# Stage two of a macaron block: both halves of the hidden layer in one 512-column product, their sums on GpSimd

## What was changed

In stage two the products of the high weights with the high and with the low activations, two matmuls of 256 columns, become one of 512 columns: `hhi` and `hlo` now lie side by side, and the result goes to the two halves of a PSUM bank. The low weights' product still goes to the first half. VectorE adds half the bias to each half and multiplies by the gate in one operation, into SBUF. GpSimd adds the halves into `facc`, two adds an expert, then the last expert's bias term, which VectorE now computes before expert 4 instead of before expert 0. The fold takes `facc` and the two halves of expert 6 as three products for each 128 tokens. Stage one keeps its arithmetic.

```diff
--- before.py
+++ after.py
@@ -67,6 +67,7 @@
 DMA_CASTS = (0, 1)
 DPOW_AT = NPAIR - 1
 CASTS_AHEAD_OF = 7
+SUMS = NE - 2 + 2 * (NE - 2)
 
 
 def macaron(nc, x, experts, attn_weights, params, identity, decay_shapes, out, gate_rows):
@@ -146,8 +147,11 @@
         gT = sb("gT", [NE, SEQ])
         gbc = sb("gbc", [P, NE, SEQ])
         hF = sb("hF", [P, NF, PAIR * SEQ])
-        hhi = sb("hhi", [P, NH, PAIR * SEQ], F32R)
-        hlo = sb("hlo", [P, NH, PAIR * SEQ], F32R)
+        hsplit = sb("hsplit", [P, NH, 2, PAIR * SEQ], F32R)
+        hhi, hlo = hsplit[:, :, 0, :], hsplit[:, :, 1, :]
+        half_b2 = sb("half_b2", [P, NE])
+        weighted_halves = sb("weighted_halves", [P, 2, 2, SEQ])
+        end_term = sb("end_term", [P, SEQ])
         end_gated = sb("end_gated", [P, SEQ])
         half_gate = sb("half_gate", [P, TL])
         neg_xc = sb("neg_xc", [P, TL, P])
@@ -433,12 +437,16 @@
                     up_high(k, p, i)
                     up_low(k, p, i)
 
+            def halves(e):
+
+                return down_ps[e % 4][:, :].rearrange("p (h s) -> p h s", h=2)
+
             def down(k, p):
                 e = p // PPE
                 if p % PPE == 0:
 
                     if e >= 4:
-                        pe.wait_ge(sum_done, (NE - 2) * k + e - 3)
+                        pe.wait_ge(*((sum_done, e - 3), (gate_done, NE - 1 + e - 3))[k])
                     if e == 2:
 
                         pe.wait_ge(gT_done, k + 1)
@@ -462,11 +470,22 @@
                     for i in range(PAIR):
                         d = (p % PPE) * PAIR + i
                         cols = slice(i * SEQ, (i + 1) * SEQ)
-                        pe.matmul(dst, w2lo[:, e, tile(d)], hhi[:, slot(k, p), cols], start=(d == 0), stop=False)
-                        pe.matmul(dst, w2hi[:, e, tile(d)], hhi[:, slot(k, p), cols], start=False, stop=False)
-                        if i == 0:
-                            pe.wait_ge(*lo_of(k, p))
-                        last = pe.matmul(dst, w2hi[:, e, tile(d)], hlo[:, slot(k, p), cols], start=False, stop=(d == DQ - 1))
+                        if k == 0:
+                            pe.matmul(dst, w2lo[:, e, tile(d)], hhi[:, slot(k, p), cols], start=(d == 0), stop=False)
+                            pe.matmul(dst, w2hi[:, e, tile(d)], hhi[:, slot(k, p), cols], start=False, stop=False)
+                            if i == 0:
+                                pe.wait_ge(*lo_of(k, p))
+                            last = pe.matmul(dst, w2hi[:, e, tile(d)], hlo[:, slot(k, p), cols],
+                                             start=False, stop=(d == DQ - 1))
+                        else:
+                            if d:
+                                pe.matmul(dst, w2lo[:, e, tile(d)], hhi[:, slot(k, p), cols], start=False, stop=False)
+                            if i == 0:
+                                pe.wait_ge(*lo_of(k, p))
+                            last = pe.matmul(halves(e), w2hi[:, e, tile(d)], hsplit[:, slot(k, p), :, cols],
+                                             start=(d == 0), stop=(d == DQ - 1))
+                            if d == 0:
+                                pe.matmul(dst, w2lo[:, e, tile(d)], hhi[:, slot(k, p), cols], start=False, stop=False)
                 last.then_inc(down_ready, 1)
 
             def logits(k):
@@ -499,7 +518,7 @@
             def end_rows(t, ds):
 
                 if t == 1:
-                    pe.wait_ge(sum_done, NE - 2 + NE - 4)
+                    pe.wait_ge(gate_done, NE - 1 + NE - 4)
                     pe.wait_ge(relu_done, PAIR * PHASES * NPAIR)
                 for d in ds:
                     cols = slice((d % PAIR) * SEQ + t * P, (d % PAIR) * SEQ + (t + 1) * P)
@@ -511,8 +530,13 @@
             def end_fold():
 
                 for n, t in enumerate(ORDER):
-                    pe.wait_ge(end_sum_done, TL + n + 1)
-                    pe.matmul(fold_ps[t], facc[:, tile(t)], half_ident[:, :], start=True, stop=True).then_inc(fold_ready, 1)
+                    if n == 0:
+                        pe.wait_ge(sum_done, SUMS)
+                    pe.wait_ge(gate_done, NE - 1 + NE - 2 + n + 1)
+                    pe.matmul(fold_ps[t], facc[:, tile(t)], half_ident[:, :], start=True, stop=False)
+                    for h in range(2):
+                        last = pe.matmul(fold_ps[t], weighted_halves[:, 0, h, tile(t)], half_ident[:, :], start=False, stop=(h == 1))
+                    last.then_inc(fold_ready, 1)
 
             def retrieval():
                 for n, (s, t) in enumerate(RETRIEVED):
@@ -765,6 +789,7 @@
                     dve.wait_ge(uT_done[t], k + 1)
                 dve.tensor_scalar(ub[:, :], uT[:, :], bvo[:, 0:1], None, ALU.add).then_inc(ub_done, 1)
                 if k == 0:
+                    dve.tensor_scalar(half_b2[:, :], pcol[:, COL_B2:COL_B2 + NE], 0.5, None, ALU.mult)
                     dve.tensor_scalar(neg_out_scale[:, :], pcol[:, COL_OSCALE:COL_OSCALE + 1], -1.0, None, ALU.mult
                                       ).then_inc(neg_out_scale_done, 1)
                     decay_logit()
@@ -835,17 +860,27 @@
                 dve.wait_ge(down_ready, NPAIR * k + PPE * (e + 1))
                 if e % (NE // GATE_HALVES) == 0:
                     dve.wait_ge(gbc_in[e * GATE_HALVES // NE], 16 * (k + 1))
-                dve.scalar_tensor_tensor(out=gated[e % 4], in0=down_ps[e % 4][:, 0:SEQ],
-                                         scalar=pcol[:, COL_B2 + e:COL_B2 + e + 1], in1=gbc[:, e, :],
-                                         op0=ALU.add, op1=ALU.mult).then_inc(gate_done, 1)
-
-            def add(k, e):
-
-                dve.wait_ge(gate_done, (NE - 1) * k + e + 1)
+                if k == 0:
+                    dve.scalar_tensor_tensor(out=gated[e % 4], in0=down_ps[e % 4][:, 0:SEQ],
+                                             scalar=pcol[:, COL_B2 + e:COL_B2 + e + 1], in1=gbc[:, e, :],
+                                             op0=ALU.add, op1=ALU.mult).then_inc(gate_done, 1)
+                    return
+                if e >= 2:
+                    dve.wait_ge(sum_done, NE - 2 + 1 + 2 * (e - 2))
+                both = down_ps[e % 4][:, :].rearrange("p (h s) -> p h s", h=2)
+                for tokens in (slice(0, SEQ),) if e < NE - 2 else (tile(1), tile(0)):
+                    n = tokens.stop - tokens.start
+                    dve.scalar_tensor_tensor(out=weighted_halves[:, e % 2, :, tokens], in0=both[:, :, tokens],
+                                             scalar=half_b2[:, e:e + 1], in1=gbc[:, e, tokens].unsqueeze(1).to_broadcast([P, 2, n]),
+                                             op0=ALU.add, op1=ALU.mult).then_inc(gate_done, 1)
+
+            def add(e):
+
+                dve.wait_ge(gate_done, e + 1)
                 if e == 0:
-                    dve.wait_ge((facc_set, end_bias_done)[k], 1)
+                    dve.wait_ge(facc_set, 1)
                 if e >= 1:
-                    dve.wait_ge(sum_done, (NE - 2) * k + e)
+                    dve.wait_ge(sum_done, e)
                 if e < NE - 2:
                     dve.tensor_tensor(facc[:, :], gated[e % 4], facc[:, :], ALU.add).then_inc(sum_done, 1)
                 else:
@@ -857,7 +892,7 @@
             def end_bias():
                 e = NE - 1
                 dve.wait_ge(gbc_in[GATE_HALVES - 1], 16 * PHASES)
-                dve.scalar_tensor_tensor(out=facc[:, :], in0=gbc[:, e, :], scalar=pcol[:, COL_B2 + e:COL_B2 + e + 1], in1=zF[:, :],
+                dve.scalar_tensor_tensor(out=end_term[:, :], in0=gbc[:, e, :], scalar=pcol[:, COL_B2 + e:COL_B2 + e + 1], in1=zF[:, :],
                                          op0=ALU.mult, op1=ALU.add).then_inc(end_bias_done, 1)
                 dve.wait_ge(gts_done, PHASES)
                 dve.tensor_scalar(half_gate[:, :], gts[:, :, e], 0.5, None, ALU.mult).then_inc(half_gate_done, 1)
@@ -950,17 +985,18 @@
                         lo(k, p)
                     for e in range(NE - 2):
                         if p == GATE_AT[e]:
-                            if k and e == 0:
+                            if k and e == NE // GATE_HALVES:
                                 end_bias()
                             gate(k, e)
-                            if e < NE - 3:
-                                add(k, e)
+                            if k == 0 and e < NE - 3:
+                                add(e)
                     if k and p == 0:
                         gate_norm(k)
-                add(k, NE - 3)
+                if k == 0:
+                    add(NE - 3)
                 gate(k, NE - 2)
-                add(k, NE - 2)
-                if k == 0:
+                if k == 0:
+                    add(NE - 2)
                     finish()
                     retrieval()
             last_rows()
@@ -1027,6 +1063,18 @@
                 pool.wait_ge(sq_done[t], 1)
```

(12 more changed lines are left out.)

## The program it belongs to

```python
# x: (8, 256, 128); 8 experts, hidden 512
x = x + 0.5 * ffn(layernorm(x))       # stage one
x = x + retrieval(layernorm(x))       # decayed, causal, linear
x = x + 0.5 * ffn(layernorm(x))       # stage two

def ffn(x):
    x = x + softmax(q @ k.T * scale) @ v @ Wo + bo
    gates = softmax(x @ Wg + bg)                                  # (b, s, 8)
    hmid = relu(einsum('bsh,ehd->bsed', x, W1) + b1)
    eout = einsum('bsed,edh->bseh', hmid, W2) + b2
    return x + einsum('bse,bseh->bsh', gates, eout)
```

## Where the time went without the edit

| | |
|---|---|
| time, median of 3 runs | 79.01 us (78.31 to 79.24) |
| the profiled execution's own time | 78.94 us |
| its span on the slowest core | 77.2 us |
| busy TensorE / weight loads | 71.5 / 65.4 us |
| busy VectorE / ScalarE / GpSimd | 53.7 / 53.3 / 27.1 us |
| TensorE waits for `hlo`, from 50 us on | 0.7 us in 2 waits |
| GpSimd busy from 45 us on | 0.00 us |

### Its profile

The page is one execution under the profiler, slowest core; times in us unless marked ns, Lnnn a source line. Parts: engine busy times, 40 slices in busy tenths (PEclk is TensorE's granted clock), DMA queues, the critical chain, the costliest instruction groups (busy, mean ns, idle before and its releaser), DMA issues.

```text
span 77.2 us, 1586 instructions; the slowest of 8 cores (75.4 to 77.2 us)
## 1 busy us (share of the span) xinstructions
PE 71.5 (93%) x531; PEld 65.4 (85%) x531; DVE 53.7 (70%) x144; ACT 53.3 (69%) x139; POOL 27.1 (35%) x39
## 2 busy tenths in 40 slices
PE   5999889999999999989989999899999999998870
PEld 2388779889999999978979988899999998995860
DVE  1454687660398699999687666768586829999960
ACT  1743835999999999997076355199999999872000
POOL 6220030699999995794451910000000000000000
PEclk9999999999999999999999999999999999999998
DMA  0969999998128939700000000000024910000002
GB/s 4 143 160 214 236 355 276 350 312 318 42 23 225 358 88 306 195 6 0 0 0 0 0 0 0 8 0 0 4 98 183 225 47 0 0 0 4 0 0 68
DMA packets 3207, 8.20 MB, mean 106 GB/s; under 512 B 496, under 2 KB 1408, under 8 KB 3200
## 3 DMA queue, kind: packets, MB, share of 16 engines
q1 hardware_dynamic: 2480, 6.90, 31.9%
q0 software_dynamic: 288, 1.05, 5.1%
q10 hardware_dynamic: 432, 0.16, 1.0%
HBM read 7.96 MB, written 0.15 MB: 105 GB/s over the span
## 4 chain that ended last, share of the span: by engine, by line
PE 55%; DVE 15%; DMA 11%; issue 9%; ACT 5%; SPq 0%; DVEq 0%; ACTq 0%
DMA gbc<-gate_rows 10%; PE up_ps L402 7%; PE down_ps L453 6%; DVE down_ps L838 5%; PE up_ps L531 4%; PE down_ps L469 4%; DVE hlo L808 3%; PE up_ps L415 3%; PE down_ps L339 3%; PE up_ps L416 3%; PE up_ps L421 3%; PE up_ps L309 3%; PE down_ps L465 3%; PE down_ps L466 2%; ACT hF L630 2%
## 5 line engine op out<-in xcount | busy, mean ns | idle before, releaser
L980 POOL TENSOR_TENSOR wlo<-wraw,whi 128x512 fp32r<-128x512 f32 (+1 forms) x16 | 19.6, 1254 | 4.0 <-ACT whi L569 3.0
L630 ACT ACTIVATE hF<-up_ps,pcol 128x256 f32<-128x256 f32 x42 | 17.3, 475 | 3.5 <-PE up_ps L402 2.6
L415 PE MATMUL up_ps<-zhi,wlo 128*128 128x256 f32 x54 | 15.9, 295 | 0.0
L469 PE MATMUL down_ps<-hlo,whi 128*128 128x256 f32 x50 | 14.5, 290 | 1.1 <-DVE hlo L808 0.9
L416 PE MATMUL up_ps<-zhi,whi 128*128 128x256 f32 x54 | 15.1, 279 | 0.0
L421 PE MATMUL up_ps<-zlo,whi 128*128 128x256 f32 x54 | 15.0, 278 | 0.0
L465 PE MATMUL down_ps<-hhi,wlo 128*128 128x256 f32 x50 | 14.1, 283 | 0.2 <-DVE facc L850 0.2
L466 PE MATMUL down_ps<-hhi,whi 128*128 128x256 f32 x50 | 14.0, 280 | 0.0
L808 DVE TENSOR_TENSOR hlo<-hF,hhi 128x512 fp32r<-128x512 f32 x14 | 9.7, 689 | 3.0 <-ACT hhi L637 1.4
L469 PEld LDWEIGHTS down_ps<-hlo,whi 128*128 128x128 f32 x50 | 9.4, 188 | 1.9 <-DVE hlo L808 1.9
L415 PEld LDWEIGHTS up_ps<-zhi,wlo 128*128 128x128 f32 x54 | 10.2, 188 | 0.2
(11 more groups left out here) (165 smaller groups left out, 125.4 us busy)
## 6 DMA issues: line engine op xcount, KB each, us to landing
wraw<-experts SPq DMA_DIRECT2D x8, 512.0 KB, 10.8
gbc<-gate_rows SPq DMA_DIRECT2D x4, 512.0 KB, 6.0
whi<-experts POOLq DMA_DIRECT2D x2, 512.0 KB, 5.3
shp<-decay_shapes SPq DMA_DIRECT2D x1, 192.0 KB, 6.5
wattn<-attn_weights SPq DMA_DIRECT2D x1, 132.0 KB, 4.9
wattn<-attn_weights SPq DMA_DIRECT2D x1, 128.0 KB, 3.9
xs<-x_rows SPq DMA_DIRECT2D x1, 64.0 KB, 2.1
xs<-x_rows ACTq DMA_DIRECT2D x1, 64.0 KB, 2.3
```

The source lines that it names most:

```text
L415: pe.matmul(dst, w1lo[:, e, tile(d)], zhi[:, :], start=True, stop=False)
L469: last = pe.matmul(dst, w2hi[:, e, tile(d)], hlo[:, slot(k, p), cols], start=False, stop=(d == DQ - 1))
L630: act.activation(h, up, ACT.Relu, bias=pcol[:, COL_B1 + n:COL_B1 + n + 1]).then_inc(relu_done, 1)
L980: pool.tensor_tensor(wlo[:, e, n, cols], wraw[:, e, n, cols], whi[:, e, n, cols].bitcast(F32), ALU.subtract).then_inc((w1lo_done, w2lo_don ...
```

## Measured

The edit cost 3.6% of the run time.

The changed kernel took 81.67 us (median of 4, 81.52 to 82.9) against 78.78 us before: a ratio of 1.0361, 95% interval 1.0275 to 1.0447, so slower by about 2.8 us. The prediction was 79.5 us, range 78.5 to 80.6.

What follows compares the result with a forecast made beforehand. It took TensorE to bound stage two until its last microseconds, where the fold now waits for GpSimd. Its terms, -0.3 + 0.9, gave about +0.6 us on 79.01; it forecast 79.5 us, range 78.5 to 80.6.

Steps and rivals of the forecast that it cites:

- the start of the fold: End of stage two: expert 5's weighting ends near 71.0 us, two GpSimd sums and bias term follow, fold at 73.4 against 73.66.
- The size of a sum: GpSimd in stage two: a 256-element operation with two inputs takes 0.74 us, about 0.8 with handover, 1.6 us an expert.
- slow sums: GpSimd's sums run at 0.95 us beside VectorE's traffic, eleven lose 1.7 us more, time 81.3 us; slower by over 2%: 0.15.
- TensorE about 1 us earlier at the fold: End of stage two: VectorE saves 0.1 us an expert and the first weighting avoids the gate wait, so TensorE may arrive earlier.
- Wide products save 0.25 us: Stage two on TensorE: 28 wide products replace 56 narrow ones, saving an estimated 0.009 us each, 0.25 us in all.
- The fold grows by 0.9 us, all of it at the end: Fold on TensorE: six products instead of two add 0.9 us, all before the last rows and last VectorE operation.

## Afterwards

### Why the prediction was wrong

**The main cause.** The change gives GpSimd eleven dependent sums and a bias term, and TensorE's closing products wait for the last of them: TensorE stood 1.75 us before the fold (the products that transpose and halve the sum). Two things made that wait. GpSimd needed 1.0 us for each of ten sums (64.62 to 74.58 us), 2.0 us an expert, while VectorE's weightings of experts 1 to 5 ended 1.9 us apart (64.53 to 72.04 us), so GpSimd was 0.9 us behind when the last was ready. And behind that weighting two sums and the bias term had still to come, 2.4 us, where TensorE had 1.6 us of other work left (72.04 to 73.61 us). With one sum an expert instead of two the wait was 0.2 us, the stretch of stage two (from the gate logits to the end of the last VectorE operation) went from 26.93 to 24.70 us, and the kernel took 79.44 us. On cores that were not late before, the change had made the stretch grow by 3.48 us (23.45 to 26.93). It adds up from the traces: 0.57 us as TensorE reaches the last expert's rows later, 1.92 us more between there and the fold, nearly all of it the wait, and 0.99 us for the longer fold.

**The failed step: the start of the fold.** The prediction let GpSimd's last three operations, 0.8 us each, follow at once on expert 5's weighting, which it expected to end at 71.0 us. That put the fold at 73.4 us, 23.2 us after the logits of the core it was read from; it came 24.4 us after them. The last three operations did take 2.4 us (72.92 to 75.30). But the weighting ended 0.3 us later than supposed (21.1 us after the logits, not 20.8), and GpSimd was still on expert 4's second sum, so another 0.9 us passed. The prediction had itself noted that two sums took 1.6 us against 1.45 us of matmuls (the round of one pair, up and down, in which one expert is weighted); it put the backlog from that at nothing. These 1.2 us are the larger part of the miss: the profiled execution grew by 2.7 us where the terms of the prediction add up to 0.6 (which is 79.6 us, 0.1 more than it forecast). The rest is 0.1 us in the fold and 0.7 us in the start of the logits, below.

**The size of a sum.** The 0.74 us came from an operation of GpSimd at 29.63 us, in stage one, next to which VectorE read its first operand from PSUM:

```profile
29.35 0.69 DVE L808 TENSOR_TENSOR hlo<-up_ps,hhi 128x512 fp32r<-128x512 f32 x1
```

In stage two VectorE's splits read both operands from SBUF, and the sums took 0.89 us in the mean, the first 1.25 us. With stage two's hidden layer kept in PSUM they took 0.74 us. By the Trainium skill, page "SBUF — State Buffer", section "Who interferes with whom", a VectorE instruction with two SBUF inputs contends with a GpSimd instruction that reads SBUF; this trace agrees, with 1.25 us against 0.72 us for a sum of the same size. But with the hidden layer in PSUM the stretch was only 0.7 us shorter, since GpSimd then waited 1.85 us for weightings, and the kernel still took 80.87 us. The prediction had named slow sums, 0.95 us each and 81.3 us, as the way to a clear loss, and gave a loss 0.15. The time is close to the measured 81.67 us, but slow sums alone do not make it, so the closeness of that figure is in part luck.

**TensorE about 1 us earlier at the fold.** Right, for its arrival at the last products before the fold, on the core it was read from; wrong in general. That core reached the last expert's rows 22.1 us after the logits before, 21.2 after the change, because expert 0's weighting no longer waits for the second half of the gates. Moving the bias term alone, in the old kernel, made all its cores end within 0.04 us of each other, so the wait for the gates had been their lag. On cores where the gates had landed in time the rows began at 20.6 before, so they lost 0.6 us. That loss too came from GpSimd: it stretched VectorE's `half_gate`, an operation of two elements a partition in the way of the next weighting and split, from 0.16 to 0.70 us. With one sum an expert `half_gate` took 0.15 us and the rows came at 20.5, although one split still took 1.04 us instead of 0.69 and the last expert's bias term 0.96 us instead of 0.48.

**Wide products save 0.25 us.** The prediction took that from what a product of 256 columns costs beyond its columns. They save next to nothing: 0.23 us for 512 columns against twice 0.115. The Trainium skill, page "TensorE: Matmul & The Clock Gate", section "Wait — 56ns, not 53.3ns?", gives a start-to-start time of the columns at 2.4 GHz plus about 2.5 ns, by which joining two would save an estimated 2.5 ns; the steps here are a little longer than that, and agree that the columns are the cost. With 21 of the 28 cut in two again, the fold and the end stayed where they were on the cores that kept their clock.

**The fold grows by 0.9 us, all of it at the end.** Right: 0.99 us more, and with two products in place of six (expert 6 left out) the stretch was 0.9 us shorter, time 80.73 us.

**From the stretch to the time.** The prediction compared with the latest core, 24.95 us after the logits. The change put all at 26.93, 2.0 us more. The other 0.7 us of the span (77.2 to 79.9) is the slowest core's logits, which began at 50.94 instead of 50.22 us. Within one execution the logits of the eight cores begin up to 1.1 us apart (49.83 to 50.94 us after the change, 49.90 to 50.59 before), and as all cores now need the same time from there, the latest starter is also the last to end.

### What to carry to other kernels

Joining two matmuls by widening the moving side is worth only what the second one costs beyond its columns, while the halves have to be added somewhere: look for that first. When dependent work goes to a slower engine, compare its time per round with the round of the engine that sets the pace, carry the backlog to the last round, add what must still follow the last input, and price it from operations next to the same kind of neighbour. Look at every core: a wait that only the slowest core shows is worth, at most, the distance to the next reason to be slow.

### What the hardware showed beyond what was expected

- A VectorE operation of two elements a partition (`half_gate`) took 0.16 us in the kernel before and 0.70 us beside GpSimd's sums; with GpSimd idle at that moment, by one sum an expert or by all sums on VectorE, 0.15 and 0.16 us again. Where it took 0.70 us TensorE reached the last expert's rows 21.2 us after the logits, with one sum an expert 20.5.
- With GpSimd's sums in place and narrow products, three of eight cores closed 0.4 to 1.1 us later than the others: after TensorE had idled 1.86 us the granted clock fell from 1.00 to 0.50, which is 1.2 GHz, and four of its matmuls in the fold took 1.06 us instead of 0.61. The other five cores had idled as long and kept 1.00, and so did every core in the profiled execution of the changed kernel after 1.75 us of idle time; what decides is not shown.
- With VectorE making the sums, at 0.43 us each against GpSimd's 0.72 us or more, the kernel was slower still, 84.05 us: the faster engine was the one with less room. Part of that is the granted clock, which fell to 0.50 on six of eight cores; the two others ended 1.2 us later than in the changed kernel.
